# A graph kernel: score fetch in steps of eight blocks, counts built by fours, a third score buffer, gathers shared out anew

## What was changed

- `score_fetch` works in 56 steps of eight blocks instead of 112 of four. One DMA loads both index rows of a step. ScalarE makes the mask of the destination ("own") side as relu(1 - (row - partition)^2), where VectorE compared. The products on the source ("other") side lie with the tile index innermost, so that the sum over it reads neighbouring elements. In RGAT ScalarE copies the raw own terms of all relations out of PSUM, and VectorE chooses the relation in two passes over half of the blocks each (`choose_own`).
- `build_counts` works with eight one-hot buffers instead of four, VectorE hands over four blocks at a time with one comparison for their four destination masks, and a snapshot is copied in three pieces instead of two.
- `attend_to_sources` has three score buffers instead of two.
- The gather groups per stage go from (88, 16, 3, 5, 0) to (84, 14, 3, 11, 0) in RGAT, and from (66, 5, 3, 5, 3) to (50, 6, 3, 6, 3) in each GAT layer.

The row pass and the arithmetic of the layers stay as they are.

```diff
-OH = 4
-L1_SPLIT = (88, 16, 3, 5, 0)
-L3_SPLIT = (66, 5, 3, 5, 3)
+OH = 8
+PIECES = 3
+L1_SPLIT = (84, 14, 3, 11, 0)
+L3_SPLIT = (50, 6, 3, 6, 3)
...
-        def score_fetch(own, own_dest, others, other_dest, row_kind, ahead):
+        def score_fetch(own, own_raw, others, other_dest, ahead, own_dest=None):
...
-            row16 = rhsf[:, 0:3 * SL].bitcast(i16).rearrange("p (j k s) -> p j k s", j=3, k=2)
-            onehots = onehot2[:, :, :, :].rearrange("p z a b -> p (z a b)").bitcast(bf16)
-            om = dxt[:, 0:SL].bitcast(bf16).rearrange("p (z s) -> p z s", z=2)
-            xm = onehots[:, 0:2 * SL].rearrange("p (z s) -> p z s", z=2)
-            if typed:
-                xm_r = [dxt[:, (1 + r) * SL:(2 + r) * SL].bitcast(bf16).rearrange("p (z s) -> p z s", z=2) for r in range(R)]
-            else:
-                xm_r = [xm]
+            first_row, own_k, other_k = (1, 0, 1) if typed else (0, 1, 0)
+            B, W = 2 * GB, 2 * SL
+            STEPS = NB // B
+            row16 = bigf[:, 4800:4800 + 3 * W].bitcast(i16).rearrange("p (j k s) -> p j k s", j=3, k=2)
+            om = dxt[:, 0:W].bitcast(bf16).rearrange("p (z s) -> p z s", z=2)
+            square = dxt[:, W:2 * W]
+            xm_r = [bigf[:, at:at + W].bitcast(bf16).rearrange("p (z s) -> p z s", z=2) for at in (7900, 8924, 1600)[0:R]]
             own3 = parts_view(0, T, no)
             at = T * no * 3 // 2 + 8
-            other3 = [parts_view(at + r * (T * nx * 3 // 2 + 8), T, nx) for r in range(R)]
-            rest = bigf[:, 4096:4096 + T * max(no, nx)].rearrange("p (t k) -> p t k", t=T)
-            pick = sm[:, 0:GB * T].rearrange("p (b h) -> p b h", b=GB)
-            prod = dxt[:, 4 * SL:4 * SL + GB * T * nx]
-            rel = sm[:, 128:128 + GB * NREL].rearrange("p (b r) -> p b r", b=GB)
+            other3 = [parts_view(at + r * (T * nx * 3 // 2 + 8), nx, T) for r in range(R)]
+            rest = bigf[:, 4096:4096 + T * no].rearrange("p (t k) -> p t k", t=T)
+            rest_x = bigf[:, 4096:4096 + T * nx].rearrange("p (k t) -> p k t", t=T)
+            prod = rhsf[:, 0:B * T * nx].rearrange("p (b k h) -> p b k h", b=B, k=nx)
+            pick = rhsf[:, 1024:1024 + B * T].rearrange("p (b h) -> p b h", b=B)
             marks = sm[:, 160:160 + R]
             with st:
                 gather_background(block, *ahead)
...
+                    def load(n):
+                        if n >= 3:
+                            act.wait_ge(other_mask, n - 2)
+                        act.dma_start(row16[:, n % 3], lo_rows[0:1, first_row:first_row + 2, n * W:(n + 1) * W].to_broadcast([P, 2, W])
+                                      ).then_inc(row_loaded[n % 3], 16)
+
+                    def keep_own(n):
+                        act.wait_ge(own_res, n + 1)
+                        b = slice(n * B, (n + 1) * B)
+                        half, b = (0, b) if n < STEPS // 2 else (1, slice(n * B - NB // 2, (n + 1) * B - NB // 2))
+                        act.activation(own_raw[half][:, b, :], ps[:, 4 + n % 2, 0:B * np_].rearrange("p (b k) -> p b k", b=B),
+                                       ACT.Copy)
+                        act.drain().then_inc(own_taken, 1)
+                    if typed:
+                        act.wait_ge(table_stored, table_ready)
+                    load(0)
+                    load(1)
+                    for n in range(STEPS):
+                        act.wait_ge(row_loaded[n % 3], 16 * (n // 3 + 1))
+                        act.activation(square, row16[:, n % 3, own_k, :], ACT.Square, bias=minus_part[:, 0:1])
+                        act.drain()
+                        if n >= 2:
+                            act.wait_ge(own_res, n - 1)
+                        act.activation(om[:, n % 2, :], square, ACT.Relu, bias=ones[:, 0:1], scale=-1.0)
+                        act.drain().then_inc(own_mask, 1)
+                        if n + 2 < STEPS:
+                            load(n + 2)
+                        if n:
+                            keep_own(n - 1)
+                    keep_own(STEPS - 1)
...
                     def masks(n):
-                        j, z = n % 3, n % 2
-                        dve.wait_ge(row_loaded[j], 32 * (n // 3 + 1))
+                        dve.wait_ge(row_loaded[n % 3], 16 * (n // 3 + 1))
                         if n >= 2:
                             dve.wait_ge(other_res, n - 1)
+                        if n >= 1:
+                            dve.wait_ge(own_mask, n)
                         for r in range(R):
-                            dve.tensor_scalar(xm_r[r][:, z, :], row16[:, j, 1, :], marks[:, r:r + 1], None, ALU.is_equal)
+                            dve.tensor_scalar(xm_r[r][:, n % 2, :], row16[:, n % 3, other_k, :], marks[:, r:r + 1], None,
+                                              ALU.is_equal)
                         dve.drain().then_inc(other_mask, 1)
-                        if n >= 2:
-                            dve.wait_ge(own_res, n - 1)
-                        dve.tensor_scalar(om[:, z, :], row16[:, j, 0, :], iota_part[:, 0:1], None, ALU.is_equal)
-                        dve.drain().then_inc(own_mask, 1)
 
                     def select(n):
-                        z, b = n % 2, slice(n * GB, (n + 1) * GB)
-                        dve.tensor_tensor(pick, bc(iota_hi[:, :], [P, GB, T], 1),
-                                          bc(hi_other["D"][:, b], [P, GB, T], 2), ALU.is_equal)
+                        z, b = n % 2, slice(n * B, (n + 1) * B)
+                        dve.tensor_tensor(pick, bc(iota_hi[:, :], [P, B, T], 1), bc(hi_other["D"][:, b], [P, B, T], 2),
+                                          ALU.is_equal)
                         dve.wait_ge(other_res, n + 1)
                         dve.drain()
-                        pr = prod.rearrange("p (b h k) -> p b h k", b=GB, k=nx)
-                        dve.tensor_tensor(pr, ps[:, 4 + z, 0:GB * T * nx].rearrange("p (b h k) -> p b h k", b=GB, k=nx),
-                                          bc(pick, [P, GB, T, nx], 3), ALU.mult)
+                        for half in range(2):
+                            hb = slice(half * GB, (half + 1) * GB)
+                            dve.tensor_tensor(prod[:, hb], ps[:, 2 * z + half, 0:GB * T * nx].rearrange("p (b k h) -> p b k h", b=GB, k=nx),
+                                              bc(pick[:, hb], [P, GB, nx, T], 2), ALU.mult)
                         dve.drain().then_inc(other_taken, 1)
-                        dve.tensor_reduce(other_dest[:, b, :], pr.rearrange("p b h k -> p b k h"), AX, ALU.add)
-                        if typed:
-                            dve.tensor_tensor(rel, bc(iota_hi[:, 0:NREL], [P, GB, NREL], 1),
-                                              bc(typ[:, b], [P, GB, NREL], 2), ALU.is_equal)
-                            dve.wait_ge(own_res, n + 1)
+                        dve.tensor_reduce(other_dest[:, b, :], prod, AX, ALU.add)
+
+                    def choose_own(half):
+                        dve.wait_ge(own_taken, STEPS // 2 * (half + 1))
+                        b = slice(half * NB // 2, (half + 1) * NB // 2)
+                        rel = dxt[:, 2 * W:2 * W + 512]
+                        raw = own_raw[half].rearrange("p b (k r) -> p b k r", r=NREL)
+                        for c in range(0, NB // 2, 112):
+                            rel_c = rel[:, 0:112 * NREL].rearrange("p (b r) -> p b r", r=NREL)
+                            dve.tensor_tensor(rel_c, bc(iota_hi[:, 0:NREL], [P, 112, NREL], 1),
+                                              bc(typ[:, half * NB // 2 + c:half * NB // 2 + c + 112], [P, 112, NREL], 2),
+                                              ALU.is_equal)
                             dve.drain()
-                            m = no // NREL
-                            pr = prod[:, 0:GB * no].rearrange("p (b k r) -> p b k r", b=GB, r=NREL)
-                            dve.tensor_tensor(pr, ps[:, 6 + z, 0:GB * no].rearrange("p (b k r) -> p b k r", b=GB, r=NREL),
-                                              bc(rel, [P, GB, m, NREL], 2), ALU.mult)
-                            dve.drain().then_inc(own_taken, 1)
-                            dve.tensor_reduce(own_dest[:, b, :], pr, AX, ALU.add)
-                        dve.drain()
+                            dve.tensor_tensor(raw[:, c:c + 112], raw[:, c:c + 112], bc(rel_c, [P, 112, no // NREL, NREL], 2),
+                                              ALU.mult)
+                            dve.drain()
+                        dve.tensor_reduce(own_dest[:, b, :], raw, AX, ALU.add)
 
...
+                    for n in range(STEPS):
+                        if n + 1 < STEPS:
                             masks(n + 1)
                         select(n)
+                        if typed and n == STEPS // 2 + 2:
+                            choose_own(0)
+                    if typed:
+                        choose_own(1)
...
```

(112 more changed lines are left out.)

## The program it belongs to

```python
agg = segment_sum(x[src], dst) / deg                     # SAGE, three times (from counts)
for r in range(3):                                       # RGAT, 4 heads, one weight per relation
    score = leaky_relu(a_s[src] + a_d[dst], 0.2)         # the terms per edge are "fetched"
    ex = exp(score - segment_max(score, dst)[dst])
    out += weights[r] * (segment_sum(ex / segment_sum(ex, dst)[dst] * h[src], dst) + bias[r])
e = leaky_relu(si[idx_i] + sj[idx_j], 0.01)              # L2: idx_j = src, idx_i = dst
e = exp(e - segment_max(e, idx_i)[idx_i])
out = gelu(segment_sum((e / segment_sum(e, idx_i)[idx_i])[:, None] * m[idx_i], idx_j))
for l in range(2):                                       # GAT, 4 heads
    e = leaky_relu(alpha_s[src] + alpha_d[dst], 0.2)
    e_exp = exp(e - segment_max(e, dst)[dst])
    out = segment_sum(h[src] * (e_exp / segment_sum(e_exp, dst)[dst])[:, :, None], dst)
```

## Where the time went without the edit

| | before |
|---|---|
| median of 3 runs | 5928.88 us (5925.24 to 5932.37) |
| profiled execution | 5924.67 us, span 5922.9 us |
| mean granted clock of TensorE | 0.738 |
| PE busy | 3106.0 us, 52% |
| DVE busy | 3554.6 us, 60% |
| ACT busy | 869.9 us, 15% |
| POOL busy | 1893.7 us, 32% |
| indirect gathers of rows (L650) | 1344, of which 448 for RGAT and 448 for each GAT layer |

### One profiled run, no edit

One profiled execution on the slowest core, in us unless ns is written; L12 is line 12 of the kernel. 1 busy time (PEld: TensorE's weight loads), 2 busy tenths in 40 slices (PEclk: granted clock), 3 DMA queues, 4 the chain that ended last, 5 costly groups with the idle time before them and its releaser, 6 DMA issues. The chain is left out here.

```text
span 5922.9 us, 73167 instructions
## 1 busy us (share of the span) xinstructions
PE 3106.0 (52%) x21570; PEld 2091.1 (35%) x21571; DVE 3554.6 (60%) x5526; ACT 869.9 (15%) x911; POOL 1893.7 (32%) x1826
## 2 busy tenths in 40 slices
PE   1144427878776959766566503534443434544354
PEld 1133313333334424433466403411123333433243
DVE  5822236656664241333688878866666877668776
ACT  2411100100016222121000010032220000000000
POOL 0177740000000000000577473000004767557674
PEclk9955558988989979888777756866665557855587
DMA  0000010000018324131556344411104755757466
GB/s 18 1 2 2 2 33 22 28 22 22 22 67 270 102 98 149 34 106 40 145 165 165 91 88 136 118 39 39 44 17 132 189 145 172 173 155 188 131 198 151
DMA packets 347715, 550.54 MB, mean 93 GB/s; under 512 B 65290, under 2 KB 213700, under 8 KB 346788
## 3 DMA queue, kind: packets, MB, share of 16 engines
q1 hardware_dynamic: 102324, 255.71, 12.3%
q10 hardware_dynamic: 187216, 202.21, 12.0%
q0 software_dynamic: 57920, 89.35, 8.1%
HBM read 400.61 MB, written 146.45 MB: 92 GB/s over the span
## 5 line engine op out<-in xcount | busy, mean ns | idle before, releaser
L650 POOL DMA_INDIRECT arena<-row_table,idx_Dsrc x896 | 938.0, 1047 | 1213.7 <-DMA row_table<-arena 883.7
L650 POOL DMA_INDIRECT arena<-rel_h_table,idx_DsrcT x448 | 472.4, 1054 | 2201.4 <-DMA rel_h_table<-arena 1990.6
L1217 PE MATMUL ps<-arena 128*128 128x512 bf16 (+1 forms) x3136 | 694.1, 385 | 187.0 <-DVEq L1196 106.6
L1193 DVE TENSOR_SCALAR arena<-arena,src_of 128x3200 bf16<-128x3200 int16 x448 | 471.8, 1053 | 337.3 <-PE ps L1217 228.2
L521 POOL DMA_INDIRECT edges_by_dst<-recst,posidx x416 | 421.7, 1014 | 401.2 <-DVEq L466 270.6
L1217 PEld LDWEIGHTS ps<-arena 128*128 128x128 bf16 x3136 | 304.2, 104 | 577.1 <-issue 313.8
L761 PE MATMUL ps<-arena,onehot 128*128 128x100 bf16 x2688 | 264.6, 284 | 420.9 <-DVEq L788 420.9
L883 PE MATMUL ps<-rhsf,onehot 128*128 128x128 f32 x2688 | 393.9, 295 | 163.3 <-DVEq L868 157.7
L1374 PE MATMUL ps<-arena 128*128 128x512 f32 (+1 forms) x1050 | 410.4, 554 | 74.8 <-ACTq L1363 70.0
L883 PEld LDWEIGHTS ps<-rhsf,onehot 128*128 128x128 f32 x2688 | 338.9, 198 | 220.4 <-issue 216.6
L1349 DVE CAST arena<-arena 128x1600 f32<-128x1600 uint16 x100 | 99.4, 994 | 462.4 <-PE ps L1374 412.0
(11 more groups left out here) (317 smaller groups left out, 5136.7 us busy)
## 6 DMA issues: line engine op xcount, KB each, us to landing
row_spill<-arena SPq DMA_DIRECT2D x336, 256.0 KB, 3.5
arena<-row_spill ACTq DMA_DIRECT2D x336, 256.0 KB, 3.9
arena<-turned_counts SPq DMA_DIRECT2D x100, 800.0 KB, 4.3
rhsf<-lo_rows_own ACTq DMA_DIRECT2D x336, 128.0 KB
arena<-running_counts SPq DMA_DIRECT2D x50, 800.0 KB, 7.0
rhsf<-lo_rows_other ACTq DMA_DIRECT2D x224, 128.0 KB
running_counts<-arena SPq DMA_DIRECT2D x25, 800.0 KB
turned_counts<-arena ACTq DMA_DIRECT2D x12, 1600.0 KB, 11.5
```

Of the source, the lines that this page charges most:

```text
L650: pool.indirect_dma_start(ring[:, j, u, :], None, table, bass.IndirectOffsetOnAxis(index[:, b:b + 1], 0)).then_inc(gathered[j], 16)
L1193: dve.tensor_scalar(src_hot[:, z, :], numbers, src_of[:, ds(i * RING + u, 1)], None, ALU.is_equal)
L1217: mm = pe.matmul(psf[:, a:a + n], dst_hot[:, z, :], src_hot[:, z, a:a + n], start=False, stop=True, skip_group_check=True)
```

## Forecast, written ahead of the run

Shorter steps were to speed up three stages, with gathers limiting what the third gives back. Counts 120, attention 145, typed fetch 55 and GAT layers 50 sum to 370 us: 5929 to about 5560 us, range 5465 to 5650.

## Timing with the edit

Run time went down by 4.7%.

The changed kernel takes 5647.79 us (5639.17 to 5655.36, 4 runs) against 5927.06 us for the kernel before in the same runs: ratio 0.9527, 95% interval 0.9511 to 0.9544, about 280 us less. The median is inside the range of 5465 to 5650 us by 2 us, and two of the four runs (5650.29 and 5655.36 us) are outside it; forecast were 5560 us.

What follows compares the result with a forecast made beforehand.

Steps and rivals of the forecast that it cites:

- attention to the sources: Source attention: a third score buffer removes VectorE's 151.6 us wait for matmuls two tiles back; vector work then bounds; minus 145 us.
- Counts: Count stage: handing over fours pays the handshake once; TensorE's 682 us plus some 60 us for snapshots, about 745 us; minus 120.
- The feared fall of TensorE's clock: Count loop, way to slower: clock 0.5 instead of 0.89, counts lose 400 us, kernel about 6080 us; chance of slower 0.03.
- Typed fetch: RGAT fetch: eight-block steps bring compute to about 330 us, but 84 groups of gathers need 420 us; minus 55 us.
- GAT layers: Both GAT layers: fetches minus 90 us each, row passes grow from 180 to about 245 us; net minus 25 each, minus 50 in all.
- the stages between: GAT middles, between fetch and row pass: forecast to change by 0 us in both layers.

## Review

### Why the prediction was right in direction and 90 us too low

The kernel gained 280 us and not the 370 that were forecast. That 5648 us still lies inside the range, which ended at 5650, is luck: one step of the sum was wrong by 78 us.

**What moved the time.** Half of the 280 us is the third score buffer of the attention to the sources. Each of 25 tiles took 20.5 us there, 6.7 of them a wait of VectorE for the matmuls of two tiles back, whose score buffer it wanted to overwrite. With three buffers a tile takes 13.9 us, and the stage went from 505 to 355 us; put back to two buffers alone, the kernel took 5790 us and the stage 505 us. The forecast (145 us, read from the 151.6 us of that wait in all tiles) was right because without the wait VectorE's own work fills the tile: its first operation of a tile now waits 3.0 us in all 25 tiles together, while TensorE stands idle for 172 us of the stage before the matmuls of a tile and so keeps up.

**Counts: 42 us instead of 120. This step failed.** The forecast was that handing over four blocks at a time pays the handshake between VectorE and TensorE once, so that only TensorE's 682 us of matmuls and 60 us for snapshots remain, 745 us. The stage took 835 us: 677 us of matmuls, 59 us for snapshots, and 99 us of a third term that the sum did not have. It is a pause of TensorE at the start of each of the 28 turns of the loop, where its queue loads 16 snapshot numbers and asserts their bounds; 27 of these pauses lie between the first and the last matmul. The profile before had 186 us in which TensorE stood still in this stage, 106.6 of them in 24 pauses put down to VectorE's masks, and those were silently taken as saved. But 24 is about the number of turns, and far from the number of hand-overs (448); with 4 more, put down to no other engine, the pauses are exactly 28. VectorE's release only happened to be the last one seen. All 28 came to 131 us before and 104 us after, so the change shortened them by 27 us, and why they were longer before is not shown. With the loads and asserts done twice they came to 265 us, one of 3.06 us grew to 8.79, and the kernel took 169 us more. The Trainium skill, "DMA: Bandwidth & Descriptors", section "Latency and other measured facts", puts the floor of such a tensor load at about 600 ns; the pause measured here is five times that, and no run tells its share from that of the asserts. The matmuls themselves gained little: where VectorE had set the pace at full clock a block took 1.61 us and now takes 1.35 us (four blocks in 5.40 us), but over the whole stage the matmul time went only from 694 to 677 us. Copying a snapshot in three pieces bought nothing: 2.49 us of stopped TensorE per snapshot against 2.38 us, and with two pieces put back the stage was some 15 us shorter.

**The clock.** The feared fall of TensorE's clock in the denser loop did not come: 0.92 granted in the counts after 0.90, which is about 136 us of the stage at 1.2 GHz after 182 (unrounded, the shares are 0.918 and 0.896). The Trainium skill, "TensorE: Matmul & The Clock Gate", section "Part 1: The HAM clock gate (the "warmup" mystery)", has the clock follow how busy TensorE has recently been, which speaks against that fear; the traces agree here. With the doubled pauses the granted clock fell to 0.85 and the matmul time rose from 677 to 692 us, so that a turn lost 6.1 us, 5.7 of them in the pause itself.

**Typed fetch: right difference, half of the reason.** Forecast were 55 us, since 84 groups of gathers would need 420 us while the compute would need 330 us. Measured were 58 us, and the 84 groups of gathers did take 434 us. They are a bound: with 88 groups the fetch took 466 us instead of 448. But with 60 groups, whose gathers ended after 312 us, the stage stayed at 450 us. The 330 us of compute were too low; a step of eight blocks takes 7.6 us, and 56 steps 425 us, 383 of them matmuls. The same 5376 matmuls had been busy for 333 us in the kernel before. The difference lies in the 1344 of them on the own side, 87 us before and 144 now, while the others went from 267 to 249; why the own side takes longer is not shown. Both bounds happened to be nearly equal, so the wrong one did no harm. The stage before was also put too short, at some 490 us: 4894 of its 5376 matmuls in 460 us make 505 us, and 506 were measured; the stage after then came out longer by about as much.

**GAT layers: the mechanism held, a side stage was missed.** It was forecast that the fetches would lose 90 us each and the row passes win back 65 us each, because the gathers run one after another in one queue. The fetches lost 88 us each and the row passes gained 68 us. The 448 gathers of the first layer took 634 us before and 627 us after, and 623 us with the old shares and the new fetch. With those old shares the two layers gained 14 and 10 us from the new fetch alone, so shorter steps are worth little there by themselves; the new shares then gave 7 us of it back. (In RGAT the new shares gained 23 us. A kernel with new shares there and old ones in the GAT layers was not run.) The step that failed was to leave the stages between at no cost: with two more groups of gathers they grew from 115 to 125 us, 22 us in both layers, so that the layers gained 10 and 7 us and not 25 each. With the old shares put back they took 115 us again.

**A new wait in the GAT fetch.** Beside the gathers, the eight-block steps ran into the load of their index rows, which is issued behind two ScalarE mask operations of 1.15 us. With 34 groups of gathers instead of 50 the step only went from 4.47 to 4.27 us; with the load issued ahead of the masks as well it took 3.32 us, and the fetch went from 236 to 183 us. With 50 groups the gathers would hold the stage at about 250 us all the same, an estimate from 200 gathers at 1.25 us each; that combination was not run.

### What to carry to other kernels

A wait may be taken off in full only where the work of the waiting engine alone bounds the loop once the wait is gone; here that held for the score buffer. For any other wait compare how often it occurs with the loops of the code: 24 pauses in a loop of 28 turns and 448 hand-overs belong to the turn, whatever the profile names as their releaser. Where work runs in the background in a single queue through several stages, add up that queue over all of them first: faster stages in front only move it into the last one. But leave it no gap either: with 34 groups of gathers in the GAT fetch instead of 50 the queue stood idle at its end, and the layer took 706 us instead of 652.

### What was not expected of the hardware

- Loading 16 numbers on TensorE's queue with their asserts stops the matmuls for 3.0 to 3.4 us in most turns, and a second set right behind it adds 5.7 us per turn (28 pauses of 104 us in all became 265 us). Why the first set costs less is not shown; part of it may be hidden behind matmuls still in flight.
- A GpSimd gather of 128 rows takes 0.94 us of the engine and 0.30 us of issue in the fetches, and mostly 1.11 us and 0.30 us in the GAT row passes; there 176 of them take 243 us, 1.38 us each.
- The load of index rows to all partitions (512 KB, median 6.5 us from issue to landing over the changed kernel) was as long as one and a half GAT steps.
